# Cross-attention in a hand-scheduled pipeline: GpSimd's order, the output projection's order and SyncE's first loads rearranged

### Which function is being tuned?

```python
q = hidden_state @ Wq + bq
k = encoder_hidden_state @ Wk + bk
v = encoder_hidden_state @ Wv + bv
...
scores = jnp.einsum('bkgld,bksd->bkgls', q, k) * scale
scores = scores + encoder_attention_mask[:, :, None, :, :]
attn = jax.nn.softmax(scores, axis=-1)
out = jnp.einsum('bkgls,bksd->bkgld', attn, v)
out = out.transpose(0, 3, 1, 2, 4).reshape(b, l, H)
out = out @ Wo + bo
x = out + hidden_state
mu = jnp.mean(x, axis=-1, keepdims=True)
var = jnp.var(x, axis=-1, keepdims=True)
return (x - mu) * jax.lax.rsqrt(var + EPS) * gamma + beta
```

### What was edited?

In the work lists, GpSimd takes c1 before attn0 and mlow3, takes bias at beat 3 in place of beat 11, and takes factors ahead of attn2; TensorE takes y0.3 at beat 15, behind y1.0 to y1.2; VectorE takes add0 at beat 0 of the next step in place of beat 15. gamma and beta of the last batch are applied by VectorE. SyncE's tasks for batches 0 and 1 stand in one explicit list, the three bias loads become one, and two of the mask scan's buffers no longer share space with the weights of the output product.

```diff
            ("q0.1", -11), ("q1.0", -11), ("q1.1", -10), ("q2.0", -9), ("q2.1", -9), ("mturn1", 8), ("vturn", -7),
-           ("q3.0", -7), ("q3.1", -7), ("y0.0", 26), ("y0.1", 27), ("y0.2", 27), ("mturn2", 12), ("y0.3", 29), ("y1.0", 29),
-           ("y1.1", 30), ("y1.2", 31), ("y1.3", 31)]
+           ("q3.0", -7), ("q3.1", -7), ("y0.0", 26), ("y0.1", 27), ("y0.2", 27), ("mturn2", 12), ("y1.0", 29), ("y1.1", 29),
+           ("y1.2", 30), ("y0.3", 31), ("y1.3", 31)]
...
-DVE_WORK = [("top3", 16), ("turn1", 17), ("add1", 33), ("scale1", 18), ("back1", 19), ("stats0", 35), ("top0", 4),
+DVE_WORK = [("top3", 16), ("add0", 32), ("turn1", 17), ("add1", 33), ("scale1", 18), ("back1", 19), ("stats0", 35), ("top0", 4),
             ("turn2", 21), ("scale2", 22), ("back2", 23), ("stats1", 39), ("top1", 8), ("turn3", 25),
-            ("scale3", 26), ("back3", 27), ("top2", 12), ("turn0", 13), ("scale0", 14), ("back0", 15), ("add0", 31)]
-POOL_WORK = [("attn0", 16), ("mlow3", 16), ("c1", -16), ("x0", -15), ("x1", -14), ("attn1", 20), ("mlow0", 4), ("k", -12),
-             ("attn2", 24), ("mlow1", 8), ("q0", -8), ("factors", 40), ("q1", -7), ("gamma0", 42), ("q2", -5), ("bias", 27),
-             ("attn3", 28), ("mlow2", 12), ("q3", -4),
-             ("gamma1", 45), ("c0", -17)]
+            ("scale3", 26), ("back3", 27), ("top2", 12), ("turn0", 13), ("scale0", 14), ("back0", 15)]
+POOL_WORK = [("c1", -16), ("attn0", 16), ("mlow3", 16), ("x0", -15), ("x1", -14), ("bias", 19), ("attn1", 20), ("mlow0", 4),
+             ("k", -12), ("factors", 40), ("attn2", 24), ("mlow1", 8), ("q0", -8), ("q1", -7), ("gamma0", 42), ("q2", -5),
+             ("attn3", 28), ("mlow2", 12), ("q3", -4), ("gamma1", 45), ("c0", -17)]
...
-SCANS_AFTER = {"x": (4, 5), "k_out": (6, 7)}
+SP_FIRST = [("c", 1), ("x", 1), ("k_out", 0), ("scan", 4), ("scan", 5), ("scan", 6), ("q_out0", 0), ("scan", 7), ("wo", 0), ("stack_k", 0),
+            ("stack0", 0), ("q_out1", 0), ("stack1", 0)]
...
-def build(nc, x, x_cols, c_cols, mask_cols, w_q, b_q, w_k, b_k, w_v, b_v, w_o, b_o, gamma, beta, out):
+def build(nc, x, x_cols, c_cols, mask_cols, b_qkv, w_q, w_k, w_v, w_o, b_o, gamma, beta, out):
     NB, L, H = x.shape
...
         wv = [sb(f"wv_{n}", [P, CH, P], F32R) for n in "hl"]
-        bias_q, bias_k, bias_v = sb("bias_q", [P, CH]), sb("bias_k", [P, 1]), sb("bias_v", [P, 1])
+        biases = sb("biases", [P, CH + 2])
+        bias_q, bias_k, bias_v = biases[:, 0:CH], biases[:, CH:CH + 1], biases[:, CH + 1:CH + 2]
         gamma_row, beta_row, bo_row = sb("gamma_row", [P, H]), sb("beta_row", [P, H]), sb("bo_row", [P, H])
...
         flag = sb("flag", [1, 1], I32)
-        mask_t = [sb(f"mask_t{u}", [P, ST, L]) for u in range(2)]
+        mask_both = sb("mask_t", [P, 2, ST, L])
+        mask_t = [mask_both[:, u, :, :] for u in range(2)]
+        scan_extra = sb("scan_extra", [P, 2, H])
...
         assert NB * L * S == SCANS * P * 2 * H
-        scan_buffer = [probs[:, 4:6, :], probs[:, 6:8, :], normed[:, :, :], resid[1][:, :, :]]
+        scan_buffer = [scan_extra[:, :, :], mask_both[:, :, :, :].rearrange("p u t l -> p u (t l)"), normed[:, :, :], resid[1][:, :, :]]
...
                         sp.wait_ge(s1_masked, PAIRS * (b - 1) + 1)
-                        sp.dma_start(mask_t[par][:, :, :], mask_cols[b]).then_inc(mask_loaded, 16)
+                        sp.dma_start(mask_t[par], mask_cols[b]).then_inc(mask_loaded, 16)
                 if name == "resid":
...
-            def step(t, par, general, scan_load=None):
+            def step(t, par, general):
                 for s in range(BEATS):
...
                         task(name, b, b_par, general)
-                        if scan_load and name in SCANS_AFTER:
-                            for i in SCANS_AFTER[name]:
-                                scan_load(i)
...
                 sp.dma_start(stage_wq[:, :, cols], w_q.rearrange("(c p) n -> p c n", p=P)[:, :, cols]).then_inc(w_in[2 + half], 16)
-            with nc.allow_non_contiguous_dma("biases, once"):
-                sp.dma_start(bias_q[:, :], b_q.rearrange("(m p) -> p m", p=P)).then_inc(biases_in, 16)
-                sp.dma_start(bias_k[:, :], b_k.rearrange("(p o) -> p o", o=1)).then_inc(biases_in, 16)
-                sp.dma_start(bias_v[:, :], b_v.rearrange("(p o) -> p o", o=1)).then_inc(biases_in, 16)
+            sp.dma_start(biases[:, :], b_qkv).then_inc(biases_in, 16)
...
                 scan_load(i)
-            step(-3, 1, None)
-            step(-2, 0, None, scan_load)
-            sp.wait_ge(scanned, 6)
-            sp.dma_start(stage_wo, w_o.rearrange("(c p) n -> p c n", p=P)).then_inc(w_in[4], 16)
+            for name, n in SP_FIRST:
+                if name == "scan":
+                    scan_load(n)
+                elif name == "wo":
+                    sp.dma_start(stage_wo, w_o.rearrange("(c p) n -> p c n", p=P)).then_inc(w_in[4], 16)
+                else:
+                    task(name, n, n % 2, None)
             for row, src in ((gamma_row, gamma), (beta_row, beta), (bo_row, b_o)):
...
                 for b in range(2):
-                    sp.dma_start(mask_t[b][:, :, :], mask_cols[b]).then_inc(mask_loaded, 16)
+                    sp.dma_start(mask_t[b], mask_cols[b]).then_inc(mask_loaded, 16)
                     sp.wait_ge(mask_loaded, 16 * (b + 1))
...
                     norm_scale(b)
-                if name in ("gamma0", "gamma1"):
+                if name in ("gamma0", "gamma1") and not (isinstance(b, int) and b == NB - 1):
                     gamma_beta(b, int(name[5]))
...
                             weight_high(1, stage_wv, wv)
-                            act.wait_ge(biases_in, 48)
+                            act.wait_ge(biases_in, 16)
                             nc.scalar.activation(bias_q[:, :], bias_q[:, :], ACT.Copy, scale=SCALE).then_inc(bias_scaled, 1)
...
                         task(name, b, b_par)
+                if isinstance(t, int) and t == NB:
+                    dve.wait_ge(rows_in, 48)
+                    for n in range(LT * (NB - 1) + 1, LT * NB + 1):
+                        lt = (n - 1) % LT
+                        dve.wait_ge(normed_act, n)
+                        nc.vector.tensor_tensor(normed[:, lt, :], normed[:, lt, :], gamma_row[:, :], ALU.mult).then_inc(gamma_done, 1)
+                        dve.wait_ge(gamma_done, n)
+                        nc.vector.tensor_tensor(normed[:, lt, :], normed[:, lt, :], beta_row[:, :], ALU.add).then_inc(out_ready, 1)
...
               "mask_cols": turned_in(np.asarray(inputs["mask_Bx1xSxS2_ff0"])[:, 0])}
+    inputs["b_qkv"] = np.concatenate([lay_out(n, np.asarray(inputs[n])).reshape(-1, P) for n in ("L0_xattn_bq", "L0_xattn_bk", "L0_xattn_bv")]).T
     arrays, args = {}, []
```

More of the change, by code:

```diff
@@ L850, in _ @@
                 steps(False)
-_INS = ["x", "x_cols", "ctx_cols", "mask_cols", "L0_xattn_Wq", "L0_xattn_bq", "L0_xattn_Wk", "L0_xattn_bk", "L0_xattn_Wv",
-        "L0_xattn_bv", "L0_xattn_Wo", "L0_xattn_bo", "L0_xattn_gamma", "L0_xattn_beta"]
+_INS = ["x", "x_cols", "ctx_cols", "mask_cols", "b_qkv", "L0_xattn_Wq", "L0_xattn_Wk", "L0_xattn_Wv", "L0_xattn_Wo", "L0_xattn_bo", "L0_xattn_gamma", "L0_xattn_beta"]
 def turned_in(a):
```

### Where does the old version spend its time?

The page is one execution under the profiler, slowest core; times in us unless marked ns, Lnnn a source line. Parts: engine busy times, 40 slices in busy tenths (PEclk is TensorE's granted clock), DMA queues, the critical chain, the costliest instruction groups (busy, mean ns, idle before and its releaser), DMA issues.

```text
span 728.1 us, 12082 instructions
## 1 busy us (share of the span) xinstructions
PE 629.1 (86%) x3746; PEld 341.2 (47%) x3746; DVE 492.5 (68%) x687; ACT 421.2 (58%) x679; POOL 345.5 (47%) x429
## 2 busy tenths in 40 slices
PE   2368898989999899989999898989999999987862
PEld 2344454545454545545454554545454545532322
DVE  2536577868767776867767677868767776878721
ACT  4215475666746575666647575756747575655530
POOL 5214334372727355371737355471737355443354
PEclk9659899999999999999999999999999999998965
DMA  8783527172644536162644527271634535170101
GB/s 304 224 242 106 169 68 204 37 185 96 166 135 124 159 96 203 58 175 81 159 140 124 159 87 212 66 182 65 168 131 124 161 100 143 45 197 3 57 4 58
DMA packets 58850, 95.05 MB, mean 131 GB/s; under 512 B 14401, under 2 KB 36929, under 8 KB 58817
## 3 DMA queue, kind: packets, MB, share of 16 engines
q1 hardware_dynamic: 58816, 94.66, 44.5%
HBM read 64.23 MB, written 29.36 MB: 129 GB/s over the span
## 4 chain that ended last, share of the span: by engine, by line
PE 43%; issue 24%; POOL 20%; ACT 4%; DVE 4%; DMA 3%; SPq 1%; POOLq 1%; ACTq 0%; DVEq 0%
PE work_bank L473 14%; PE s_pair L495 13%; PE sum_bank L528 8%; PE work_bank L480 7%; POOL cT_l L395 3%; POOL normed L418 3%; POOL resid L444 3%; POOL attn_l L401 3%; DVE tops L746 2%; POOL q_parts L432 2%; POOL normed L420 2%; ACT normed L687 2%; POOL rstd L409 1%; PE turn_bank L540 1%; ACT probs L645 1%
## 5 line engine op out<-in xcount | busy, mean ns | idle before, releaser
L746 DVE TRANSPOSE_TENSOR_REDUCE tops<-s_pair 128x32 f32<-128x1024 f32 x256 | 319.7, 1249 | 180.7 <-PE s_pair L495 179.2
L645 ACT ACTIVATE probs<-s_pair 128x1024 f32<-128x1024 f32 x256 | 261.7, 1022 | 214.6 <-PE s_pair L495 214.6
L495 PE MATMUL s_pair<-q_stack,k_stack 50*128 50x512 f32 (+1 forms) x1024 | 202.4, 467 | 25.7 <-DVE tops L746 10.9
L401 POOL TENSOR_TENSOR attn_l<-attn,attn_h 128x256 fp32r<-128x256 f32 x64 | 46.8, 731 | 291.8 <-ACT attn_h L675 291.8
L495 PEld LDWEIGHTS s_pair<-q_stack,k_stack 50*128 50x128 f32 (+1 forms) x1024 | 81.7, 193 | 139.6 <-DVE tops L746 73.9
L528 PE MATMUL sum_bank<-probs,v_ones 128*32 128x512 f32 x1024 | 143.4, 633 | 1.1 <-ACT probs L645 1.1
L473 PE MATMUL work_bank<-xT_h,wq_h 128*128 128x256 f32 x256 | 79.4, 310 | 4.7 <-DVE wq_l L817 4.7
L480 PE MATMUL work_bank<-wo_h,attn_h 128*128 128x512 f32 x128 | 60.6, 473 | 15.3 <-POOL attn_l L401 15.3
L473 PE MATMUL work_bank<-xT_h,wq_l 128*128 128x256 f32 x256 | 73.0, 285 | 0.0
L473 PE MATMUL work_bank<-xT_l,wq_h 128*128 128x256 f32 x256 | 73.0, 285 | 0.0
L473 PEld LDWEIGHTS work_bank<-xT_h,wq_h 128*128 128x128 f32 x256 | 49.3, 193 | 27.8 <-issue 27.5
(11 more groups left out here) (72 smaller groups left out, 821.2 us busy)
## 6 DMA issues: line engine op xcount, KB each, us to landing
q_scratch<-q_parts SPq DMA_DIRECT2D x32, 512.0 KB, 3.2
q_stack<-q_scratch SPq DMA_DIRECT2D x64, 256.0 KB, 4.3
c_full<-in_ctx_cols SPq DMA_DIRECT2D x16, 512.0 KB, 4.2
x_full<-in_x_cols SPq DMA_DIRECT2D x16, 512.0 KB, 3.8
q_stack<-q_scratch SPq DMA_DIRECT2D x64, 128.0 KB, 5.1
resid<-in_x SPq DMA_DIRECT2D x16, 512.0 KB, 3.4
out_y<-normed SPq DMA_DIRECT2D x15, 512.0 KB, 5.8
k_scratch<-k_parts SPq DMA_DIRECT2D x16, 256.0 KB, 2.1
```

What stands on the lines that cost most here:

```text
L401: nc.gpsimd.tensor_tensor(low, attn[grp % 2][:, :], high.bitcast(F32), ALU.subtract).then_inc(attn_low, 1)
L495: last = nc.tensor.matmul(dst[:, h, :], k_stack[par][r, grp, st * P:(st + 1) * P], q_stack[par][r, GROUPS * grp + 2 * pair:GROUPS * grp + ...
L645: nc.scalar.activation(probs[:, 2 * (i % 4):2 * (i % 4) + 2, :], s2_pair[:, :, :], ACT.Exp).then_inc(exp_done, 1)
L746: nc.vector.tensor_reduce(tops[:, grp, st, :].rearrange("p (k n) -> p k n", k=2)[:, :, 16 * pair:16 * (pair + 1)], s1_pair[:, :, :].rearra ...
```

### What were the times without the change?

| what | before |
|---|---|
| median of 3 runs, us (lowest to highest) | 729.33 (729.10 to 732.65) |
| profiled execution, us | 729.88, span 728.1 |
| mean granted clock of TensorE in the span | 0.925 |
| PE busy | 629.1 us (86%), 3746 matmuls |
| DVE / ACT / POOL busy | 492.5 / 421.2 / 345.5 us |
| PE busy in 320 to 360 us | 37.34 of 40 us, clock 0.96 |
| PE busy in 0 to 40 us | 12.64 of 40 us |
| PE busy in 700 to 729 us | 11.13 of 29 us, clock 0.62 |
| POOL normed L418, 128x512 | 1309 ns each, x32 |
| DVE scan L827 as seen in the chain, 128x1024 | 2.27 us for two |

### What did the forecast say?

TensorE was taken to set the pace in the steady steps, idling mostly for GpSimd. Savings of 52 us in steps, 6 + 4 in the tail and 3 at the head sum to 65 us, giving 665 us, range 651 to 684.

### Faster or slower?

| | before | after |
|---|---|---|
| median, us (4 runs each) | 729.62 (729.10 to 732.65) | 659.64 (656.60 to 660.70) |
| profiled execution, us | 729.88, span 728.1 | 659.39, span 657.6 |
| mean granted clock in the span | 0.925 | 0.957 |
| PE busy, us | 629.1 (86%) | 600.0 (91%) |
| DVE busy, us | 492.5 | 514.4 |

What follows compares the result with a forecast made beforehand.

Steps and rivals of the forecast that it cites:

- The main cause: At each step's start TensorE's k projection waits for c1, behind attn0 and mlow3 on GpSimd; moving it saves 1.8 us.
- The clock behind the gap: After c1's wait the clock is down; without it the k projection and score matmuls save 1.4 us more per step.
- The wait of the last product of the first row tile (y0.3) for GpSimd: Later in each step y0.3 waits for attn3, behind bias on GpSimd; taking bias earlier saves 0.8 us.
- The sum: Steady steps: 1.8 + 0.8 + 1.4 = 4.0 us saved per step, 52 us in 13 steps.
- The tail: Last chain: 2.3 us from bias, 3.7 from nine output matmuls moved ahead, some 4 from factors and VectorE's gamma and beta.
- The head: First loads: one bias load, and q's transfers no longer queued behind scans; 3 us allowed.
- one bias load saves an issue of 2.42 us in the chain: At the kernel's start, a single bias load takes one 2.42 us issue out of the chain, part of the 3 us allowed.
- The other side: k.0 waits for add0's bank: a few tenths of a us per step; at worst 1 us longer steps, 0.02 slower.

### Why was the prediction right, and where its terms were not?

The kernel became 70 us faster, 659.64 us where 665 was forecast, and the reason given first was the right one.

- **The main cause.** At each step's start TensorE waited 1.8 us for the low half of the second c chunk (c1), because GpSimd took it behind two tasks that wait for ScalarE. That order alone, put right in the old kernel, brought 686.55 us where the old kernel beside it had 728.72, 42 us less; put back in the new kernel, it cost nearly as much: 697.10 us where the new one had 659.64, 37 us more. So it is more than half of the 70 us either way; the rest comes of the other moves. (By the spans of the profiles it is 48 us first and 36 last, but the profile of c1's order alone is of the fastest of four executions.)
- **The clock behind the gap.** The forecast gave it 1.4 us a step beside the wait. That is the right price of one fall of the clock: in the old kernel's loop the steps with slowed matmuls behind the gap took 41.2 us in the mean, the two without 39.69 and 39.76; with c1's order put back in the new kernel they took 39.8 and 38.4. What failed is that every step has one. Behind the same gap of 1.82 us the clock fell in seven of nine loop steps of the old kernel, which is 1.1 us a step, and in four of nine with c1's order put back in the new one, 0.6 us a step. With c1's order changed alone none fell in the profiled execution, but in the two slowest of the four the mean clock was 0.945 and 0.943 in place of 0.960. Why a step has a fall and the next has none is not shown.
- **The wait of the last product of the first row tile (y0.3) for GpSimd.** The forecast took 0.8 us a step and named bias's move as what takes it away. The wait did go, but not by that move: with bias put back to its old place in the new kernel the steps stayed at 36.48 us, and bias moved alone in the old kernel left 0.3 us of the wait. What is left is y0.3's own later place, behind three other products; it was not moved alone. From c1's order alone (37.82 us a step) to the whole change (36.57) a step lost 1.25 us, 0.5 more than the 0.75 us of y0.3's wait; 0.14 of that came with the loads and their buffers (36.71 with the old ones), the rest is not explained.
- **The sum.** 4.0 us a step was forecast, 4.27 measured in the loop. That the two are close is in part luck: the clock's part was 1.1 and not 1.4, and an unexplained rest of some 0.5 us a step that the forecast did not have made up for it. The forecast counted 13 steps; the gain ran through all fifteen between the first and the last residual load, 58.1 us in place of 52, and this is where most of the missing 5 us lie.
- **The tail.** About 10 us were forecast and 9.2 measured behind the last load, but not term by term. From the start of the last exponentials to the end of the output product it took 16.8 us and takes 9.0, so 7.8 us went, where 2.3 us for bias and 3.7 us for nine output matmuls that run earlier had been forecast; behind that it took 13.0 us and takes 11.3, where some 4 us had been put down to factors and VectorE's gamma and beta. Bias moved alone in the old kernel shortened the stretch behind the last load by 1.9 us. Put back in the new kernel it lengthened it by 1.2 us only, because the last chain now runs from the exponentials to TensorE and no longer through GpSimd. The other moves were not tried one by one.
- **The head.** 3 us were allowed for the loads, and the first residual load did go out 3.2 us earlier, at 78.7 us in place of 81.9. That the two agree is luck, as far as the runs show: the new loads alone gave 730.75 us, no gain, with that mark at 81.1 us, and the old loads with the new lists had it at 78.9. The mark itself moves as much for other reasons: it stood at 80.8 us with only bias put back, and at 77.2 with only c1's order changed. The step that did not hold is "one bias load saves an issue of 2.42 us in the chain": the one load goes out 3.3 us earlier but takes 8.44 us to land where the last of the three took 5.47, and ScalarE used the biases at 12.24 us in place of 12.57. Likewise q's last load goes out at 30.34 us in place of 34.52 and takes 8.47 us in place of 5.47, so that TensorE's first scores start 1.2 us earlier. VectorE's first maximum starts at 41.13 us where it was 40.95, although the scores were there at 39.75; the profile shows nothing that it waited for. The Trainium skill, in "DMA: Bandwidth & Descriptors", section "Queues, rings and completion order", says that the descriptors which one engine issues are consumed in ring order on each DMA engine. The 8.47 us of q's load, issued behind the scan's last piece and the 1 MB of output weights, agree with that; that these two are what holds it was not tried.
- **What the loads are worth in the new kernel** stays open. With the old loads and the new lists the kernel took 664.60 us, 5.0 more than the whole change, which was run at another time; the profiled executions are 0.5 us apart, but at like mean clocks (0.958 and 0.957) the spans are 663.2 and 657.6 us. A part of it stands in the steps and not at the head: 36.71 us each with the old loads and 36.57 with the new.
- **The other side.** The feared wait of the k projection for VectorE's first residual sum, which the change moved a beat later, hardly came: between 80 and 560 us TensorE's matmuls show no wait at all, and of its weight loads between 100 and 580 us ten waited for that sum, 4.4 us together.

### What carries over to other kernels?

Where an engine takes its tasks in a fixed order, look for the task on which the bottleneck waits and ask what stands in front of it: a task that is ready but queued behind one that is not costs its whole delay, and nothing needs to get faster to win it back. Price a gap on TensorE with what the granted clock does behind it, and count the steps in which it falls: here one fall cost about 1.4 us each time, but behind the same gap it came in four to nine of nine steps, from kernel to kernel. And judge an earlier issue of a transfer by when it lands and when its reader starts, not by when it goes out.

### What did the runs show of the hardware that was not expected?

VectorE got 22 us busier (492.5 to 514.4 us) with no work added but four operations of 0.7 us. It is one line: the scaling of the attention output took 450 ns in the mean before and takes 823 after.

```profile
L777 DVE TENSOR_TENSOR attn_t<-sums_t,recip 128x256 f32<-128x256 f32 x64 | 52.7, 823 | 2.2
```

The shortest of them take 0.42 us, before and after. In the timeline of after the same instruction starts while GpSimd works and ends 0.28 us behind GpSimd's instruction:

```profile
292.04 1.28 POOL L420 TENSOR_TENSOR normed<-normed,beta_row 128x512 f32<-128x512 f32 x1
...
292.30 1.30 DVE L777 TENSOR_TENSOR attn_t<-sums_t,recip 128x256 f32<-128x256 f32 x1
```

The Trainium skill, in "SBUF — State Buffer", section "SBUF: two separate sides", describes a pair of ports that VectorE (with two inputs from the state buffer) and GpSimd hold by turns for a whole instruction. This trace agrees, with 1.30 us in place of 0.42. More than one of the moves puts the two side by side: with bias moved alone in the old kernel the line takes 834 ns in the mean, and with bias put back in the new one still 836. It cost this kernel nothing that TensorE's waits show.

The granted clock behind one and the same gap of 1.82 us fell in some steps and stayed full in others. With c1 put back in the new kernel, stretches of 40 us at 0.96 and at 1.00 take turns from 200 to 360 us; the old kernel stands at 0.96 in most of them, but at 1.00 from 120 to 200 and from 440 to 480 us.

The new loads and buffers changed TensorE's steady steps too. Between 120 and 540 us the projection matmuls (128 by 128 on 128x256, as `xT_h,wq_l`) took 281 ns in the mean in each of the four kernels with the old loads and 277 or 278 ns in each of the four with the new ones, whatever their work lists. Which of the moved buffers or loads does it was not tried.

Behind the mask's flag, on which the kernel branches, the engines did not come back at once: ScalarE's next instruction started 7.6 us after the flag was set (32.02 to 39.63 us) where it had been 3.9 us in the old kernel (31.75 to 35.65), with nothing in the profile that it waited for. What holds it was not tried.
